# Householder reduction, last two block rows: the matrix-vector sum becomes a column of the panel correction's sum, and two steps are reordered

**Profile.** The page is one execution under the profiler, slowest core; times in us unless marked ns, Lnnn a source line. Parts: engine busy times, 40 slices in busy tenths (PEclk is TensorE's granted clock), DMA queues, the critical chain, the costliest instruction groups (busy, mean ns, idle before and its releaser), DMA issues. The chain is left out here.

```text
span 4235.4 us, 79792 instructions
## 1 busy us (share of the span) xinstructions
PE 3271.0 (77%) x24066; PEld 2417.1 (57%) x24066; DVE 3317.2 (78%) x21458; ACT 1772.3 (42%) x6701; POOL 99.7 (2%) x185
## 2 busy tenths in 40 slices
PE   5888887777787777777775877877868328999997
PEld 5777776776676666766664544434434314555554
DVE  7988988988898888988888888898889973333332
ACT  2343343333334444433333645655656202444443
POOL 0000000000000000000001000000000001100000
PEclk5555555555555555555555988998989669999999
DMA  3000000000000000000000000000000000000000
GB/s 104 2 2 2 2 2 2 2 2 2 1 2 1 1 1 2 1 1 1 2 1 1 1 1 1 1 1 1 1 1 1 1 20 0 6 6 11 5 6 10
DMA packets 15177, 22.31 MB, mean 5 GB/s; under 512 B 621, under 2 KB 10394, under 8 KB 14234
## 3 DMA queue, kind: packets, MB, share of 16 engines
q1 hardware_dynamic: 14746, 17.20, 1.3%
HBM read 10.90 MB, written 6.29 MB: 4 GB/s over the span
## 5 line engine op out<-in xcount | busy, mean ns | idle before, releaser
L1275 PE MATMUL hh_redc<-hh_rc,g_ones 128*128 128x1 f32 x1020 | 299.2, 362 | 288.8 <-DVE hh_rc L893 288.8
L1244 PEld LDWEIGHTS hh_yps<-hh_XR,g_ag 128*128 128x128 bf16 x11469 | 486.3, 114 | 60.2 <-issue 58.2
L1275 PEld LDWEIGHTS hh_redc<-hh_rc,g_ones 128*128 128x128 f32 x1020 | 255.7, 311 | 356.9 <-DVE hh_rc L893 356.9
L1244 PE MATMUL hh_yps<-hh_XR,g_ag 128*128 128x3 bf16 x11469 | 417.7, 167 | 45.9 <-issue 44.0
L1172 ACT ACTIVATE hh_ry<-hh_z,g_ident 128x1 f32<-128x1 f32 x510 | 150.2, 294 | 671.6 <-DVE hh_z L884 644.7
L1278 PE MATMUL hh_upd<-hh_ry,g_ones 128*128 128x2 f32 x1020 | 284.4, 348 | 94.7 <-DVE hh_ry L905 74.7
L616 PE MATMUL p_gate<-p_hs,g_wihT 128*128 128x256 f32 (+2 forms) x624 | 319.6, 619 | 16.2 <-DVE p_hh L473 9.1
L1278 PEld LDWEIGHTS hh_upd<-hh_ry,g_ones 128*128 128x128 f32 x1020 | 255.4, 311 | 123.0 <-issue 122.5
L532 ACT ACTIVATE p_ga<-p_gate,g_bl 128x256 f32<-128x256 f32 (+2 forms) x312 | 175.5, 564 | 333.1 <-PE p_gate L618 227.8
L1705 DVE TENSOR_TENSOR g_YT<-ew_C,ew_PR 128x56 f32<-128x56 f32 x1280 | 276.9, 216 | 41.7
L1250 PE MATMUL hh_upd<-hh_PNL,g_ident 128*128 128x2 f32 (+30 forms) x990 | 303.1, 398 | 0.0
(11 more groups left out here) (487 smaller groups left out, 7841.1 us busy)
## 6 DMA issues: line engine op xcount, KB each, us to landing
out_dram<-p_ob SPq DMA_DIRECT2D x16, 256.0 KB, 2.3
g_V<-in_adj_dram SPq DMA_DIRECT2D x1, 1024.0 KB, 5.5
lstm_weights<-g_wihT SPq DMA_DIRECT2D x1, 1024.0 KB, 4.0
lstm_weights<-g_whhT SPq DMA_DIRECT2D x1, 1024.0 KB, 6.0
g_wihT<-lstm_weights SPq DMA_DIRECT2D x1, 1024.0 KB, 4.7
g_whhT<-lstm_weights SPq DMA_DIRECT2D x1, 1024.0 KB, 6.9
g_w<-in_L_gnn_W_dram SPq DMA_DIRECT2D x1, 512.0 KB
su_w<-in_L_gnn_W_dram SPq DMA_DIRECT2D x2, 128.0 KB
```

The costliest lines, as they stand in the source:

```text
L1244: mm = t.matmul(yps[:, 3*mb:3*mb+3], Ab[:, k, nb, mb*P:(mb+1)*P], XH[:, nb, 1::2], start=(nb==kb and k==0), stop=(nb==3 and k==2))
L1275: t.matmul(redc[:, j:j+1], ones[:], rc[:], start=True, stop=True).then_inc(S['redc'], 1)
```

**Timings so far.**

| what | value |
|---|---|
| time, median of 3 runs (lowest to highest) | 4237.03 us (4235.42 to 4237.93) |
| profiled execution: its own time, its span | 4237.08 us, 4235.4 us |
| busy VectorE, TensorE, ScalarE | 3317.2 us (78%), 3271.0 us (77%), 1772.3 us (42%) |
| `corrected` (L884), all block rows | 494 times, median 154 ns, first at 63.8, last at 2279.7 us |
| of these with one or two block rows left | 41 or 42 in the row of each shape that the view lists |
| `sum_g` (L863), `prod_g` (L858) | 494 times each, median 216 ns each |
| TensorE idle before the dot product's spreading (L1275) | 288.8 us, released by VectorE's `dot_uz` (L893) |
| granted TensorE clock, 1396 to 2280 us | 0.50 in every window read |

**Reference program.**

```python
x = x + _L0_gnn_ref(...)          # three products with adj
x = x + _L1_gnn_ref(...)          # normalised adjacency, two batch norms
# _L2_gnn_ref:
deg = jnp.sum(A, axis=0) + jnp.sum(A, axis=1) - jnp.diagonal(A)
d_inv_sqrt = jnp.where(deg > 0, jax.lax.rsqrt(deg), 0.0)
L_norm = d_inv_sqrt[:, None] * (jnp.diag(deg) - A) * d_inv_sqrt[None, :]
_, U = jnp.linalg.eigh(L_norm)
agg = jnp.einsum('mn,bnd->bmd', U.T, features)
out = jax.nn.relu(agg @ W1 + b1) @ W2 + b2
return jnp.einsum('nm,bmd->bnd', U, out)
# then x = x + _L3_gnn_ref(...)   # two graph products, LSTMs over windows
```

**Modification.** In `step_2` and `step_3` (kb of 2 or 3) `matvec_sum` writes its sum into column 2j of `prodg`, behind the 2j products of `prod_g`. `sum_g` adds 2j+1 columns in place of 2j and writes z itself, so `corrected` is not called there. The order of the steps also changes: in `step_2` `vector_u` and `sum_g` stand ahead of `inverses`; in `step_3` `reciprocals` stands ahead of `prod_g`, `refined` ahead of `sum_g`, and `vector_u` ahead of `prod_c`. `step_0`, `step_1` and the other engines' programs are as before.

```diff
--- before.py
+++ after.py
@@ -860,7 +860,10 @@
                 def sum_g(r, kb, j):
                     c = slice(kb, 4)
                     v.wait_ge(S['prodg'], pcount(r))
-                    v.tensor_reduce(sumg[:, c], prodg[:, c, 0:2*j], AX.X, ALU.add).then_inc(S['sumg'], 1)
+                    if kb<2:
+                        v.tensor_reduce(sumg[:, c], prodg[:, c, 0:2*j], AX.X, ALU.add)
+                    else:
+                        v.tensor_reduce(z[:, c], prodg[:, c, 0:2*j+1], AX.X, ALU.add).then_inc(S['z'], 1)
                 def prod_c(r, kb, j):
                     c = slice(kb, 4)
                     v.wait_ge(S['row'], pcount(r))
@@ -873,14 +876,12 @@
                 def matvec_sum(r, kb, j):
                     c = slice(kb, 4)
                     v.wait_ge(S['yps'], r)
-                    v.tensor_reduce((zs if j else z)[:, c], yps[:, 3*kb:12].rearrange("p (a b) -> p a b", b=3), AX.X,
+                    to = z[:, c] if j==0 else zs[:, c] if kb<2 else prodg[:, c, 2*j]
+                    v.tensor_reduce(to, yps[:, 3*kb:12].rearrange("p (a b) -> p a b", b=3), AX.X,
                             ALU.add).then_inc(S['zs'], 1)
                 def corrected(r, kb):
                     c = slice(kb, 4)
-                    if kb>=2:
-                        v.wait_ge(S['sumg'], pcount(r))
-                    else:
-                        v.wait_ge(S['zs'], r)
+                    v.wait_ge(S['zs'], r)
                     v.tensor_tensor(z[:, c], zs[:, c], sumg[:, c], ALU.add).then_inc(S['z'], 1)
                 def dot_uz(r, kb, j):
                     c = slice(kb, 4)
@@ -975,10 +976,9 @@
                     matvec_sum(r, kb, j)
                     refined(r)
                     prod_g(r, kb, j)
+                    vector_u(r, kb)
+                    sum_g(r, kb, j)
                     inverses(r)
-                    sum_g(r, kb, j)
-                    vector_u(r, kb)
-                    corrected(r, kb)
                     prod_c(r, kb, j)
                     dot_uz(r, kb, j)
                     factor(r)
@@ -993,13 +993,12 @@
                     matvec_sum(r, kb, j)
                     signed_norms(r)
                     half_root(r)
+                    reciprocals(r)
                     prod_g(r, kb, j)
-                    reciprocals(r)
+                    refined(r)
                     sum_g(r, kb, j)
-                    refined(r)
-                    corrected(r, kb)
+                    vector_u(r, kb)
                     prod_c(r, kb, j)
-                    vector_u(r, kb)
                     inverses(r)
                     dot_uz(r, kb, j)
                     factor(r)
```

**After the run.** The edit saved 1.0% of the run time.

| | before | after |
|---|---|---|
| time, median of 4 runs (lowest to highest) | 4237.48 us (4235.42 to 4238.70) | 4195.74 us (4191.48 to 4197.03) |
| profiled execution: its own time, its span | 4237.08 us, 4235.4 us | 4195.26 us, 4193.5 us |
| start of the last dot product of u and z | 2280.14 us | 2237.72 us |
| VectorE instructions | 21458 | 21211 |

The changed kernel takes 0.990 of the time before (95% interval 0.9884 to 0.9915), 41.7 us less. The prediction said 4209 us, between 4200 and 4220: the direction was right, but the measured gain is larger than the forecast one.

The account below looks back on a forecast made before the run. It took VectorE's queue up to the dot product of u and z to set the pace; 12 us (kb = 2) plus 17 us (kb = 3) make 29, less one for waits: 4209 us, between 4200 and 4220.

Parts of the forecast that it names:

- the direction: Whole kernel: faster by over 0.2% with 0.94, within 0.2% with 0.04, slower with 0.02.
- What was said to bound the kernel: VectorE's queue from half root to dot product of u and z; TensorE idles until then, everything behind keeps its distances.
- The term of kb = 2: Products to dot product 0.67 us instead of 0.79; taken as 0.10 us over 124 steps, 12 us.
- figure for short panels: kb = 2, products to dot product: about 0.08 us less in short panels, against 0.12 us.
- The 0.04 us: kb = 2: time for which the dot product waits on results, said to go along with the addition's 0.07 us slot.
- The term of kb = 3: Half root to dot product 0.09 to 0.20 us less; taken as 0.14 over 123 steps, 17 us.
- one microsecond for waits on TensorE's product for the panel row: Taken off the 29 us sum, since that product is ready only shortly before it is used.
- The mechanism of kb = 3: Scaling and reciprocal, moved ahead of the sum, fill VectorE's waits for the correction's row or its own results.
- The rival for the other side: u ahead of the sum delays its result by 0.05 us in each of 247 steps: 4249 us; slower with 0.02.

**Why the prediction was right in its direction and too small.**

The kernel works through the matrix in four block rows. The change acts in the last two: kb = 2 (124 corrected steps, two block rows left) and kb = 3 (123 steps, one left). j counts the steps inside a panel of 32 columns, and the correction's instructions grow with j. In each step VectorE forms the correction's products (`prod_g`), then their sum (`sum_g`), and before the change an addition joined that sum with the matrix-vector product to z; u is the step's other vector, made from the scaling, which needs a reciprocal.

The main cause of the outcome: VectorE takes its instructions in order, and ahead of the dot product of u and z, for which TensorE waits in each step, some of them stood right behind the one whose result they needed. Taking out the addition, and moving other instructions into these waits, brings the dot product 40.6 us earlier over the 247 corrected steps (16.6 us with kb = 2, 24.0 us with kb = 3). That is nearly all of the 41.7 us that the time fell, and TensorE's wait for the dot product is 40.5 us shorter.

**What was said to bound the kernel held.** The prediction let the start of the dot product decide, with everything behind it at its old distances. With kb = 2 the distance from dot product to next column is 0.91 or 0.92 us before and after. With kb = 3 it became 0.028 us shorter, and the way from there to the next half root 0.010 us longer.

**The term of kb = 2 was mis-sized: 0.10 us a step, measured 0.134.** The step was: the addition's slot of 0.07 us goes, and 0.04 us of waiting with it, 0.12 us in all for long panels and 0.08 us for short ones. For a late step (j = 21) this was near: predicted 0.67 us from the correction's products to the dot product, measured 0.65, before 0.79. What failed was the figure for short panels: measured over j 1 to 9 it is 0.126 us, nearly what late steps gain (0.131). The prediction shows no working for its 0.08. It comes out if the distance from the panel row's products to the dot product is left at its old mean of 0.117 us; but in the kernel before, that distance held a wait for the addition's result (the dot product started 0.035 us after that result), and in the changed kernel it is 0.071 us. The 0.04 us had the wrong place in the late step, too: there the dot product started 0.08 us after the addition's end and did not wait for it. The wait was that of the sum for the products (1502.75 to 1502.79).

**The term of kb = 3 was mis-sized: 0.14 us a step, measured 0.195.** The step was: the reciprocal and the scaling move ahead of the sum and fill waits, 0.09 us early in a panel and 0.20 us late, 0.14 in the middle. The laid-out distances from half root to dot product were near (early predicted 0.89 us, measured 0.87; late predicted 0.99, measured 0.96), but both gains are a difference of such distances, and so came out 0.02 to 0.03 us low: measured 0.11 us for j 1 to 9 and 0.23 for j above 20. One distance that no longer holds a wait is that from the inverses (a second reciprocal, just ahead of it) to the dot product, 0.118 us before, when the dot product waited for u, and 0.075 after; whether the prediction kept the old one its text doesn't show. Averaged over all steps this part is 0.176 us, and 0.018 us net came behind the dot product, where none was expected.

The two mis-sized terms make some 4 and 7 us. The prediction also took off one microsecond for waits on TensorE's product for the panel row, and no such wait came: with kb = 3 `prod_c`, which reads that product, starts on average 0.12 us or more after it is ready, where an instruction that waits for it starts 0.04 us after. Another microsecond of the measured time is not of the change: the dot product of step 256 was already 1.8 us early, and the work behind the last one took 0.6 us longer.

**The mechanism of kb = 3 was the right one.** With the reciprocal alone put back behind the correction's products, the gain of that block row falls from 24.0 to 3.2 us, and the kernel takes 4211.82 us: late in a panel the reciprocal had filled 0.12 us in which VectorE waits for TensorE, and put back it stands right ahead of the scaling, which waits for it. With u alone put back behind the panel row's products, 12.9 us are lost (4204.90 us).

**Not said, and it is what makes the change work: the parts don't simply add up.** With the sum moved into the column and the addition gone, but in the old order, the kernel took 4219.41 us; with the new order alone, the addition kept, 4223.34 us. With kb = 2 the parts alone give 8.7 and -1.4 us, together 16.6. There the new order saves a wait ahead of the sum, and the addition, which needs the sum's result, takes it back at once.

**The rival for the other side came about in part, without its cost.** The prediction feared that u, placed ahead of the sum, would hold it up. With kb = 2 the sum does start later behind the products, 0.256 us in place of 0.207 for j 1 to 9 and 0.312 in place of 0.297 for j above 20. But it writes z itself, so z is ready 0.15 us sooner early in a panel (0.43 us after the products' start, before 0.58) and 0.19 us sooner late.

What stays open: the 1.8 us by which the profiled kernel was ahead before step 256, 1.0 us of it at the first step of all, and part of the 5.7 us by which the time behind the last dot product differs between the six profiles. The granted clock gives 3.3 us of these: from the first product of `p_conv` to the first of `p_gate`, near the end of the kernel and unchanged, it was 0.88 in three profiles (before, the whole change, the new order alone) and 0.94 in the other three, and that stretch took 56.2 to 56.3 us against 52.9 to 53.0. Two moves were never tested alone: with kb = 3 the scaling ahead of the sum, and with kb = 2 u ahead of the sum apart from the inverses behind it.

The addition's slot on VectorE, from its start to the next one's, is 0.07 us. The Trainium skill, page "Vector Engine (DVE) Microarchitecture Reference", section "Measured stream behaviour on trn2", gives about 75 ns per instruction after queue overlap as a fixed cost, beside a cost per column; the traces agree for the addition and the reciprocals (0.07 to 0.08 us), but u and the scaling, of one or two elements per partition too, take 0.13 to 0.14 us.

An instruction that needs the result of the one just ahead starts some 0.04 us after its end, and one that doesn't starts 0.08 us before it. The reciprocal put back shows it: the scaling right behind it starts 0.20 us after it, where an instruction that doesn't need a reciprocal starts 0.07 or 0.08 us after. The Trainium skill, page "VectorE: DVE Perf Modes", section "The DRAIN you can't avoid", holds that a semaphore between chained VectorE instructions costs nothing extra, measured there on eight copies. For the short instructions here the traces differ, by 0.12 us for the scaling right behind its reciprocal; no run took a semaphore away and left the order, so need and semaphore are not told apart.

**What to carry to other kernels.**

In a chain of short dependent instructions like this one, on one in-order engine, count an instruction as its slot and a dependence on the neighbour as a further tenth of a microsecond (0.12 us here); put independent work between each producer and its reader, and first of all ahead of an instruction that waits for another engine. Remove an instruction and search the order in one go, since either alone may bring little or nothing. When laying out a new order from old distances, use slots plus the wait for each result, not distances that hold an old wait, and do it for a short and a long panel both.

**What the runs showed of the hardware.**

A VectorE instruction that follows another without needing it starts about 0.08 us before the other's recorded end (0.22 us recorded, 0.13 to 0.14 from start to start; 0.15 recorded, 0.07 from start to start), and one that needs its result about 0.04 us after that end (2250.09 to 2250.13).

The dot product itself is shorter if nothing held it up. With kb = 3 it is recorded with 0.159 us on average (123 steps), and its accumulator is read 0.085 us after its start, in the kernels where u is two instructions ahead and the dot product waits for it (before, the column alone, u put back); with u further ahead 0.139 us and 0.065 us (the whole change, the order alone, the reciprocal put back). The distance to the next column follows it: 0.92 us against 0.89 to 0.90. With kb = 2, on two elements per partition, the difference is smaller: for j 1 to 9 0.161 us where it waited (before) and 0.154 us where it didn't (the whole change). So this instruction costs up to 0.02 us beyond its wait when it waits for a result.
